# Padding a 32-row matmul to 128 rows in an expert stage

**Profile.** One profiled execution on the slowest core, in us unless ns is written; L12 is line 12 of the kernel. 1 busy time (PEld: TensorE's weight loads), 2 busy tenths in 40 slices (PEclk: granted clock), 3 DMA queues, 4 the chain that ended last, 5 costly groups with the idle time before them and its releaser, 6 DMA issues. The chain is left out here.

```text
span 2944.2 us, 52493 instructions
## 1 busy us (share of the span) xinstructions
PE 2804.3 (95%) x16110; PEld 2361.6 (80%) x16110; DVE 1887.8 (64%) x4333; ACT 1417.8 (48%) x2997; POOL 755.6 (26%) x919
## 2 busy tenths in 40 slices
PE   7999999999999899999999999966999999999998
PEld 6888888888888788889888988854776776776776
DVE  6666776666667666667766776656554554554554
ACT  4555565555555555555555555532343333333333
POOL 3323333233333333333333333228000000000000
PEclk9999999999999999999999999987999999999999
DMA  2000000100000100000010000013000000000000
GB/s 77 19 15 15 25 19 1 60 16 25 19 15 16 45 26 19 15 15 26 5 44 16 14 25 14 5 62 113 1 22 23 1 22 15 8 22 16 8 15 8
DMA packets 40082, 68.19 MB, mean 23 GB/s; under 512 B 3920, under 2 KB 17680, under 8 KB 39312
## 3 DMA queue, kind: packets, MB, share of 16 engines
q1 hardware_dynamic: 39824, 65.30, 7.0%
HBM read 56.90 MB, written 8.39 MB: 22 GB/s over the span
## 5 line engine op out<-in xcount | busy, mean ns | idle before, releaser
L296 POOL TENSOR_SCALAR prob<-prob,rtotal 128x1024 f32<-128x1024 f32 (+7 forms) x512 | 385.5, 753 | 1270.0 <-DVE rtotal L470 1270.0
L525 DVE TENSOR_TENSOR pTl<-ps_t,pTh 128x512 fp32r<-128x512 f32 (+3 forms) x768 | 407.8, 551 | 107.4 <-ACT pTh L399 91.3
L354 ACT ACTIVATE prob<-ps_s,least 128x1024 f32<-128x1024 f32 (+7 forms) x512 | 377.6, 737 | 109.0 <-DVE least L465 108.8
L465 DVE CUSTOM_DVE_ANT_0 ps_s<-ps_s,mask 128x1024 f32<-128x1024 f32 (+7 forms) x512 | 388.2, 758 | 26.6 <-PE ps_s L599 22.3
L399 ACT ACTIVATE pTh<-ps_t 128x512 fp32r<-128x512 f32 (+3 forms) x768 | 347.5, 490 | 71.7 <-PE ps_t L649 71.7
L649 PE MATMUL ps_t<-ident,prob 128*128 128x128 f32 x2304 | 347.0, 277 | 32.4 <-POOL prob L296 18.2
L1036 DVE TENSOR_TENSOR hTl<-hid,hTh 128x512 fp32r<-128x512 f32 x178 | 138.2, 777 | 358.4 <-ACT hTh L915 358.4
L611 PE MATMUL ps_w<-pTl,vh 128*128 128x256 f32 (+1 forms) x1280 | 359.3, 281 | 0.0
L611 PE MATMUL ps_w<-pTh,vh 128*128 128x256 f32 (+1 forms) x1280 | 353.4, 276 | 6.0 <-DVE pTl L525 5.9
L611 PE MATMUL ps_w<-pTh,vl 128*128 128x256 f32 (+1 forms) x1280 | 359.1, 281 | 0.0
L649 PEld LDWEIGHTS ps_t<-ident,prob 128*128 128x128 f32 x2304 | 260.5, 141 | 86.9 <-DVE pTl L525 41.2
(11 more groups left out here) (126 smaller groups left out, 5989.9 us busy)
## 6 DMA issues: line engine op xcount, KB each, us to landing
w_raw<-in_wqk SPq DMA_DIRECT2D x64, 256.0 KB, 3.3
e_raw<-in_moe SPq DMA_DIRECT2D x22, 384.0 KB, 3.1
wv_raw<-in_wv SPq DMA_DIRECT2D x32, 256.0 KB, 3.0
wo_raw<-in_wo SPq DMA_DIRECT2D x32, 256.0 KB, 2.7
attn<-projected SPq DMA_DIRECT2D x9, 512.0 KB, 4.2
res<-in_attn_query SPq DMA_DIRECT2D x9, 512.0 KB, 4.0
x<-in_attn_query SPq DMA_DIRECT2D x4, 1024.0 KB, 7.0
projected<-acc SPq DMA_DIRECT2D x4, 1024.0 KB, 4.8
```

The lines of the kernel that those rows point to most:

```text
L296: pool.tensor_scalar(e, e, rtotal[:, r % 4:r % 4 + 1], 1.0, ALU.mult, ALU.mult).then_inc(prob_ok, 1)
L354: act.activation(prob[:, r % 4, 0:nb * n].rearrange("p (b n) -> p b n", b=nb), ps_s[:, r % 2, 0:nb, 0:n], ACT.Exp, bias=least[:, r % 4:r % ...
L465: dve.tensor_tensor_reduce(sc, sc, mask[:, T - nb * n:].rearrange("p (b n) -> p b n", b=nb), 1.0, HUGE, ALU.add, ALU.min, least[:, r % 4:r ...
L525: dve.tensor_tensor(lo, src, hi.bitcast(F32), ALU.subtract).then_inc(tr_lo, 1)
```

**Old kernel.**

| what | value |
|---|---|
| time of the runs | 2948.87 us |
| span of the profiled execution | 2944.2 us |
| TensorE (PE) busy | 2804.3 us, 95% |
| weight loads (PEld) busy | 2361.6 us, 80% |
| VectorE (DVE) busy | 1887.8 us, 64% |
| ScalarE (ACT) busy | 1417.8 us, 48% |
| GpSimd (POOL) busy | 755.6 us, 26% |
| first and last ps_c matmul | 2024.4 and 2931.3 us |

**Task.**

```python
x = query                                          # (4, 1024, 256) float32
x = x + layernorm(attention(layernorm(x), ...))    # 16 heads of 128, causal
# then, over all 4096 tokens, h = layernorm(x):
logits = h @ gate_w.T                              # 16 experts
scores = softmax(logits)
topk_w, topk_idx = top_k(scores, 6)
cw = zeros((T, 16)).at[arange(T)[:, None], topk_idx].add(topk_w)
for e in range(16):                                # hidden width 176 each
    g = h @ w_gate[e].T
    u = h @ w_up[e].T
    y = y + cw[:, e:e+1] * ((silu(g) * u) @ w_down[e].T)
x = x + layernorm(y)
```

**Patch.** The tiles sel, sel_raw and cwT get 128 partitions in place of 32, and the matmul, whose text is the same, now takes 128 rows of both operands. The host pads sel with zero rows, so each of the 22 transfers of sel carries 64 KB in place of 16 KB. GpSimd writes zeros to cwT once at the start of the stage; ScalarE waits for that, and goes on writing rows 0 to 31 only.

```diff
-        sel_raw = sb("sel_raw", [2 * E, P])
-        sel = sb("sel", [2 * E, FT, P], F32R)
+        sel_raw = sb("sel_raw", [P, P])
+        sel = sb("sel", [P, FT, P], F32R)
...
-        cwT = sb("cwT", [2 * E, 2, G], F32R)
+        cwT = sb("cwT", [P, 2, G], F32R)
...
+        cw_0 = sem("cw_0")
...
             pool.sem_inc(result, 1)
+            pool.memset(cwT[:].bitcast(F32), 0.0).then_inc(cw_0, 1)
...
                 elif part == "spread":
-                    misc_copy(m0 + 5, cwT[:, z], ps_m[0:2 * E, :])
+                    misc_copy(m0 + 5, cwT[0:2 * E, z], ps_m[0:2 * E, :])
...
             act.wait_ge(const_in, 3 * DMA)
+            act.wait_ge(cw_0, 1)
...
-        "sel": sel.reshape(2 * E, FT, P),
+        "sel": np.pad(sel, ((0, P - 2 * E), (0, 0))).reshape(P, FT, P),
```

**Outcome.** Change in run time: -2.5%.

| | before | after |
|---|---|---|
| time, median of 4 runs | 2948.38 us (2946.70 to 2950.63) | 2873.71 us (2871.76 to 2875.81) |
| ratio after to before | | 0.9746, 95% interval 0.9732 to 0.9760 |
| span of the profiled execution | 2944.2 us | 2871.2 us |
| first to last ps_c matmul | 2024.4 to 2931.3: 906.9 us | 2018.4 to 2858.5: 840.1 us |
| first transpose of attn to first ps_c | 1976.44 to 2024.44: 48.0 us | 1978.78 to 2018.36: 39.6 us |

The gain is 74.7 us. The two profiled executions put it in two places: 66.8 us in the loop (906.9 - 840.1) and 8.4 us in the front of the first group (48.0 - 39.6), 75.2 us together. The attention ahead of both took 2.3 us more in the one after, so their spans differ by 73.0 us.

The account below looks back on a forecast made before the run. The prediction took TensorE's issue order in the expert stage to set the time. It summed 2949 - 69 (gaps closed) + 3 (waits on VectorE) + 1 (additions) = 2884 us, range 2877 to 2896.

Parts of the forecast that it names:

- the seam: Expert stage, TensorE around the 32-row ps_c matmul: five start-to-start gaps take 1.55 us, not 1.15 to 1.16; 0.39 us lost.
- a change of row shape, paid going in and coming out: At ps_c, the array was read as changing row shape once each way; padding should make its cost one regular gap.
- The strongest rival: At ps_c, the hid_ok wait or bank makes the gap, so it stays; additions cost 8 and 2 us: 2958 us; slower 0.02.
- 176 x 0.39 = 69 us: In the expert loop, some 176 uses of ps_c each save 0.39 us, all on TensorE's path: 69 us.
- 3 given back to waits on VectorE: In the expert loop, routing work on VectorE delays the product with ps_c; 3 us of the saving taken off.
- the additions cost 0 to 3 us: In the expert weights' load, clearing cwT and four times the bytes for sel (1.08 MB more) cost 0 to 3 us.
- that last term: The +1 us in the forecast sum, for the additions during the expert weights' load, counted as 0 to 3 us.

**Why the prediction was right about the cause and wrong about the size.**

The main cause, as forecast: the one 32-row matmul of each tile broke TensorE's stream of 128-row matmuls, and padding it to 128 rows closed the seam. With the whole change kept and only this matmul put back to 32 rows the kernel took 2941.1 us against 2873.7 us: 67 us of the 74.7 gained.

- **That the seam is a change of row shape, paid going in and coming out: right.** With 64 rows the seam was the same (0.33, 0.43 and 0.34 us between starts where 0.23 is regular) and the time 2941.2 us. Two 32-row matmuls in a row cost one regular gap more, 0.24 us, and not a second seam. Idle time without a named releaser stood ahead of the 32-row matmul's weight load (60.6 us in all) and of the 128-row one behind it (39.8 us), and after the change ahead of neither. The Trainium skill says in "TensorEngine Tiling (Array Packing)", section Key Properties, that changing the tiling mode drains TensorE. The 0.39 us lost at the pair of changes agree with that; the draining itself is in no row.
- **The strongest rival, that a semaphore or the bank of the result makes the gap: false.** Both are the same in the kernel after, where the gap is gone. (Its time was given as 2958 us; its own terms, 8 and 2 us on 2949, make 2959.)
- **176 x 0.39 = 69 us, less 3 given back to waits on VectorE: 66 against 66.8 measured** from the first to the last of these matmuls (906.9 to 840.1 us). The size of the seam was right; that 3 us less came out nearly right was luck. They weren't given back to those waits: TensorE and its weight loads waited 5.3 us for VectorE's product ahead of the spreading matmul after the change and 5.1 us before. From one of these matmuls to the next, 158 of the 177 distances fell by 0.38 to 0.41 us. Most of what is missing lies in the first three, which together grew by 0.2 us: after the change the whole third tile ran at a granted clock of 0.50 (2020.7 to 2026.4 us), before it was 0.60 over the same tile (2026.8 to 2032.0 us). The three turns of the loop fell by 0.85 us together and not by 1.2.
- **That the additions cost 0 to 3 us while the expert weights load: wrong, and this is the step that failed.** They gave 8.4 us: the front of the first group went from 48.0 to 39.6 us. I had seen that TensorE waits there for layer norm and routing, and asked only whether the additions delay that chain; I didn't ask what sets its pace. It is VectorE, held up by GpSimd. Nine rows of the timeline in that front, the steps of layer norm and routing that write e_var, rows, lg, hit and the high parts of cw, took 23.3 us before, 14.9 after (seven shorter, two longer), and 7.3 us with GpSimd held back from its third tile on. One GpSimd operation per tile, the one that writes sel, went from 32 to 128 partitions, and with it VectorE lost less. With this operation and its transfers back at 32 partitions and the padded matmul kept, the front took 48.1 us and the kernel 2881.3 us. With the transfers alone narrow and the operation on 128 partitions it took 39.7 us and 2876.1 us. So the bytes don't matter. Why the width of that operation matters to VectorE stays open.

On that hold-up, the Trainium skill ("SBUF — State Buffer", section Who interferes with whom) says that VectorE, in the modes that use both of its port pairs, contends with GpSimd: whoever issues first has the shared pair for the whole instruction, and the other is blocked. The trace agrees that a 0.17 us operation ends with a GpSimd operation beside it, 1.41 us after its start. It also shows more than one instruction's blocking, since that one sat through the end of one GpSimd operation and the whole of the next.

The sum would have been 2949 - 69 + 3 - 8 = 2875 us with the sign of that last term right, against 2873.7 measured. With the additions free and nothing given back it gives 2880, so the range, 2877 to 2896 us, had room for 3 us of help from the additions and not for 8.

**What to carry to other kernels.**

Where a matmul with fewer than 128 rows sits in a stream of 128-row ones, compare the start-to-start gaps around it with the regular ones. If they sum to more, pad it with zeros: the padded matmul of 512 columns cost one regular gap of 0.23 us, and 64 rows were no better than 32. Where GpSimd works through a load beside a chain of short VectorE operations, compare their lengths with the same lines in a quiet stretch before calling a change there harmless or costly. Holding GpSimd back isn't free: its later work was then late, and 7.4 us won turned into 15 lost.

**What the runs showed of the hardware that was not expected.**

- Beside a load in which one GpSimd operation per tile covered 32 partitions between two of 128, the same VectorE operation at the same place took 1.41 to 1.42 us (three kernels). Where that GpSimd operation covered 128 partitions it took 0.61 to 0.62 us (four kernels), and 0.17 us undisturbed.
- A turn of the loop left TensorE idle for 4.12 us, and the granted clock was 0.50 for the next 4.2 us; with 0.94 us idle it stayed at 1.00. One matmul more in each tile of the program went with the shorter turns, 3.6 to 5.5 us a turn. No run shows why.
